# All projections of four batches moved ahead of the first attention group, and the value matmuls in halves

## What was changed

All 64 jobs now run ahead of group 0: the 16 of batch 0 before its maxima, the other 48 between them (one or two behind each of 32 maxima units). `FILL` is empty, and the groups hold no projection. The norm's scaling moves from VectorE to ScalarE, with the mean folded into a bias. The weighing of self blocks (and of the first cross block) moves from the last tile of a step to its second; that of the other seven cross blocks is cut in two halves of 256 columns, behind the second and the fourth tile. The expert weights are loaded one piece a group.

```diff
@@ -162,34 +162,28 @@
 def front_items():
 
 
-    items = [("stats", 0), ("norm", 0), split_job(0, "kc", 0, 0), ("turn", 0, 0), ("turn", 0, 1),
-             split_job(0, "q", 0), split_job(0, "k", 0), ("stats", 1), split_job(0, "qc", 0), ("norm", 1),
-             split_job(0, "kc", 0, 1), value_job(0, KS), ("turn", 1, 0), ("turn", 1, 1), value_job(0, 0),
-             ("load_self", 0), ("stats", 2), value_job(0, KS + 2), ("norm", 2), value_job(0, 2),
-             ("turn", 2, 0), ("turn", 2, 1), value_job(0, KS + 4), ("stats", 3), value_job(0, KS + 6), ("norm", 3),
-             ("turn", 3, 0), ("turn", 3, 1)]
-    beside = half_of_batch(0, 1)
-    for u in range(SELF_UNITS):
+    items = [("stats", 0), ("root", 0), ("norm", 0), split_job(0, "kc", 0, 0), split_job(0, "kc", 0, 1), value_job(0, KS),
+             value_job(0, KS + 2), ("turn", 0, 0), ("turn", 0, 1), ("stats", 1), split_job(0, "q", 0), ("root", 1),
+             split_job(0, "k", 0), ("norm", 1), split_job(0, "qc", 0), ("stats", 2), value_job(0, KS + 4), ("root", 2),
+             value_job(0, KS + 6), ("turn", 1, 0), ("turn", 1, 1), ("norm", 2), value_job(0, 0), ("load_self", 0),
+             ("stats", 3), value_job(0, 2), ("root", 3), split_job(0, "kc", 1, 0), split_job(0, "kc", 1, 1),
+             ("turn", 2, 0), ("turn", 2, 1), ("norm", 3), split_job(0, "q", 1), ("load_cross", 0), split_job(0, "k", 1),
+             split_job(0, "qc", 1), ("load_ctx", 2), ("turn", 3, 0), ("turn", 3, 1)]
+    beside = [j for b in range(1, B) for m in range(2) for j in half_of_batch(b, m)]
+    for u in range(2 * SELF_UNITS):
         items.append(("max", u))
-        if u % 3 == 2:
+        for _ in range(1 + u % 2):
             items.append(beside.pop(0))
-            if u == 5:
-                items.append(("load_cross", 0))
-    assert not beside
-    items += [("rows", 0, 0), ("load_ctx", 2), ("load_self", 1)]
-    beside = list(FRONT_OF_1)
-    for u in range(SELF_UNITS, 2 * SELF_UNITS):
-        items.append(("max", u))
-        if (u - SELF_UNITS) % 3 == 0:
-            items.append(beside.pop(0))
-            if u == SELF_UNITS + 6:
-                items.append(("load_cross", 1))
+            if items[-1] == split_job(1, "kc", 1, 1):
+                items.append(("load_ctx", 3))
+        if u == 5:
+            items.append(("load_self", 1))
+        if u == SELF_UNITS - 1:
+            items += [("rows", 0, 0), ("load_cross", 1)]
     assert not beside
     return items
 
 
-FRONT_OF_1 = [split_job(1, "q", 0), split_job(1, "k", 0), split_job(1, "kc", 0, 0), split_job(1, "qc", 0),
-              split_job(1, "kc", 0, 1), value_job(1, KS)]
 LN_STEPS = 2 * QT + ROOT_STEPS
 
 
@@ -223,13 +217,12 @@
 RAWS = 2
 
 
-FILL_STEPS = (0, 2, 4, 6, 8, 10)
-FILL_I = 1
-_places = [(n, step) for n in range(NG) for step in FILL_STEPS]
+FILL_AT = {2: GH - 1, 4: GH - 1, 6: GH - 1, 8: 0, 10: 0}
+_places = [(n, step) for n in range(NG) for step in FILL_AT]
 _chunks = [(f, c) for f, job in enumerate(FILL) for c in range(chunks_of_job(job))]
 FILL_CHUNK = dict(zip(_places, _chunks))
 FILL_DONE = {place: f for place, (f, c) in FILL_CHUNK.items() if c == chunks_of_job(FILL[f]) - 1}
-FILL_GROUPS = max(n for n, step in FILL_CHUNK) + 1
+FILL_GROUPS = max((n for n, step in FILL_CHUNK), default=-1) + 1
 
 
 def needed_by(n, kind):
@@ -364,7 +357,8 @@
         b_col = {n: sb(f"b_{n}", [P, CH]) for n in ("q", "k", "qc", "kc")}
         stats = sb("stats_a", [P, QT, 6])
         mean_var = [sb(f"mean_var_a{i}", [P, QT, 2]) for i in range(2)]
-        rstd = sb("rstd_a", [P, QT])
+        rstd = [sb(f"rstd_a{b}", [P, QT]) for b in range(B)]
+        centre = [sb(f"centre{b}", [P, QT]) for b in range(B)]
         root = sb("root_a", [P, 3, QT])
         stacks = [Stacks(ctx, nc, i) for i in range(2)]
         q_self, k_self = [t.q_self for t in stacks], [t.k_self for t in stacks]
...
@@ -519,24 +514,17 @@
                         job = FILL[FILL_DONE[n, step]]
                         store(job)
                         begun.append(job)
-                        if job == LAST_CTX[1]:
-                            reached_apart(sp, fill_ready, FILL.index(job) + 1, sp_passed)
-                            load_ctx(3)
 
             pieces = [(e, which) for e in range(E) for which in range(2)]
             for n in range(NG - 2):
                 if n:
                     store_fill(n - 1, (10,))
-                store_fill(n, (0,))
                 reached_apart(sp, scores_ready, (n * STEPS + KS) * GH, sp_passed)
                 assert needed_by(n + 2, 0) < len(begun)
                 load_stacks(0, n + 2)
-                if n < E:
-                    load_weights(*pieces.pop(0))
-                if n >= FILL_GROUPS:
+                if n == 0:
                     stored_through(sp, len(STAGED) - 1, sp_passed)
-                    for _ in range(2):
-                        load_weights(*pieces.pop(0))
+                load_weights(*pieces.pop(0))
                 store_fill(n, (2, 4, 6, 8))
                 reached_apart(sp, scores_ready, (n * STEPS + STEPS) * GH, sp_passed)
                 assert needed_by(n + 2, 1) < len(begun)
@@ -560,6 +548,7 @@
             pool.affine_select(out=ident[:, :], in_=ident[:, :], compare_op=ALU.not_equal, fill=1.0,
                                base=0, pattern=[[-1, P]], channel_multiplier=1).then_inc(consts, 1)
             pool.wait_ge(consts, 1)
+            pool.wait_ge(xn_ready, 1)
             stacks[0].set_ones(pool)
             pool.wait_ge(stacks[0].ones_set, 2 * LANES)
             pool.affine_select(out=mask_rows[0:LANE, :], in_=mask_rows[0:LANE, :], compare_op=ALU.not_equal, fill=1.0,
...
@@ -703,8 +691,10 @@
                             copy_rows(1, n)
                         if (step, i) == ROWS_AT[0] and nxt:
                             copy_rows(0, n + 1)
-                        if i == FILL_I + 1 and (n, step) in FILL_DONE:
+                        if i == 0 and (n, step) in FILL_DONE and FILL_AT[step] == 0:
                             copy_fill(FILL_DONE[n, step])
+                        if i == 0 and (n, step - 1) in FILL_DONE and FILL_AT[step - 1] == GH - 1:
+                            copy_fill(FILL_DONE[n, step - 1])
                     if step == LAG - 1 and prev:
                         copy_sums(1, n - 1)
                     if step == KS + LAG - 1:
@@ -725,9 +715,18 @@
             for item in FRONT:
                 if item == FRONT_JOBS[0]:
                     act.wait_ge(b_loaded, 16 * N_BIASES)
-                if item[0] == "norm":
+                if item[0] == "root":
                     act.wait_ge(ln_step, item[1] * LN_STEPS + 2 * QT + 1)
                     act.activation(root[:, 1, :], root[:, 0, :], ACT.Sqrt).then_inc(root_ready, 1)
+                if item[0] == "norm":
+                    b = item[1]
+                    act.wait_ge(centre_ready, b + 1)
+                    if b >= 2:
+                        act.wait_ge(front_ready, front_count(("turn", b - 2, CH - 1)))
+                    for j in range(QT):
+                        ins = act.activation(xn[b % 2][:, j, :], x_in[b][:, j, :], ACT.Identity,
+                                             bias=centre[b][:, j:j + 1], scale=rstd[b][:, j:j + 1])
+                    ins.then_inc(xn_ready, 1)
                 if item[0] == "turn":
                     act.wait_ge(front_ready, front_count(item))
                     act.activation(xnT[item[1]][:, item[2], :], front_bank(item)[:, :], ACT.Identity).then_inc(xT_copied, 1)
@@ -784,16 +783,11 @@
                     dve.bn_aggr(mv[:, j, :], stats[:, j, :]).then_inc(ln_step, 1)
                 root_input(dve, mv[:, :, 1], LN_EPS, root, ln_step, b * LN_STEPS + 2 * QT)
 
-            def norm(b):
-
-                mv = mean_var[b % 2]
-                inverse_of_root(dve, root, rstd[:, :], ln_step, b * LN_STEPS + 2 * QT + 1, root_ready, b + 1)
-                if b >= 2:
-                    dve.wait_ge(front_ready, front_count(("turn", b - 2, CH - 1)))
-                for j in range(QT):
-                    ins = dve.tensor_scalar(xn[b % 2][:, j, :], x_in[b][:, j, :], mv[:, j, 0:1], rstd[:, j:j + 1],
-                                            ALU.subtract, ALU.mult)
-                ins.then_inc(xn_ready, 1)
+            def centre_rows(b):
+
+                inverse_of_root(dve, root, rstd[b][:, :], ln_step, b * LN_STEPS + 2 * QT + 1, root_ready, b + 1)
+                dve.scalar_tensor_tensor(centre[b][:, :], mean_var[b % 2][:, :, 0], -1.0, rstd[b][:, :],
+                                         ALU.mult, ALU.mult).then_inc(centre_ready, 1)
 
             def split_low(item):
                 _, b, name, m, blk = item
...
@@ -976,11 +970,12 @@
                                     rounded(q_cross[slot][rows, h % LH, :]), start=True, stop=True)
                 ins.then_inc(scores_ready, 1)
 
-            def weigh(n, step, slot):
+            def weigh(n, step, slot, part=None):
 
```

(32 more changed lines are left out.)

## What the kernel has to compute

```python
# x: (4, 512, 256), ctx_512: (4, 1024, 128), all float32; 16 heads of 16
n = layernorm(x)
q, k, v = heads(n @ Wq + bq), heads(n @ Wk + bk), heads(n @ Wv + bv)
y = softmax(causal(q @ k.T / 4)) @ v
qc, kc, vc = heads(n @ Wcq + bcq), heads(ctx_512 @ Wck + bck), heads(ctx_512 @ Wcv + bcv)
y = y + softmax(qc @ kc.T / 4) @ vc
x = x + merge(y) @ Wp + bp
# then a mixture of 8 experts, 2 a row, on layernorm(x), added to x
```

## Baseline

| what | value |
| --- | --- |
| median of three runs (lowest, highest) | 1065.95 us (1061.19, 1075.3) |
| profiled execution, its own time and its span | 1077.03 us, 1075.3 us |
| busy in the span: TensorE, VectorE, ScalarE, GpSimd | 947.9, 610.6, 484.6, 344.0 us |
| first score matmul of group 0 | at 109.21 us |
| busy from 300 to 400 us: TensorE, VectorE, ScalarE; granted clock | 96.00, 73.54, 68.36 us; 0.98 |
| row maximum of a 512-column tile on VectorE (684 ns, overlapping), exponential of one on ScalarE | 320.8 us for 507, 289.9 us for 543 (from 145 us on) |
| a split job's high half on ScalarE, its low half on VectorE | 0.687, 0.751 us |
| normalising 256 columns on VectorE | 507 ns, sixteen times |
| last L621 (the sum of the last group) | at 728.88 us |

### One profiled run, no edit

One profiled execution on the slowest core, in us unless ns is written; L12 is line 12 of the kernel. 1 busy time (PEld: TensorE's weight loads), 2 busy tenths in 40 slices (PEclk: granted clock), 3 DMA queues, 4 the chain that ended last, 5 costly groups with the idle time before them and its releaser, 6 DMA issues. The chain is left out here.

```text
span 1075.3 us, 16713 instructions
## 1 busy us (share of the span) xinstructions
PE 947.9 (88%) x5163; PEld 475.2 (44%) x5164; DVE 610.6 (57%) x1227; ACT 484.6 (45%) x1007; POOL 344.0 (32%) x561
## 2 busy tenths in 40 slices
PE   4678999999999999999999998895737999999994
PEld 2423543333443344433434343324635666666662
DVE  5556678767777867877877776302762323323231
ACT  2111667766666766766766665642210111111110
POOL 7000242532433343334212211204001455454551
PEclk9775899998999999999988987857655999999997
DMA  7385343662554454245335333003300122222221
GB/s 250 112 225 137 100 97 106 184 148 89 135 136 102 143 149 114 72 113 130 86 103 148 76 100 94 2 1 122 137 0 15 35 48 40 48 44 44 44 44 20
DMA packets 65013, 102.00 MB, mean 95 GB/s; under 512 B 12048, under 2 KB 39440, under 8 KB 63920
## 3 DMA queue, kind: packets, MB, share of 16 engines
q1 hardware_dynamic: 55184, 90.09, 30.7%
q0 software_dynamic: 9760, 11.05, 6.2%
HBM read 63.72 MB, written 36.83 MB: 94 GB/s over the span
## 5 line engine op out<-in xcount | busy, mean ns | idle before, releaser
L754 DVE TENSOR_REDUCE neg_max<-ps_max 128x1 f32<-128x512 f32 (+3 forms) x768 | 433.6, 618 | 129.6 <-PE ps_max L866 71.1
L699 ACT ACTIVATE probs<-ps_bank 128x512 f32<-128x512 f32 (+3 forms) x768 | 373.3, 549 | 200.1 <-PE ps_bank L975 126.4
L975 PE MATMUL ps_bank<-q_cross,k_cross 50*128 50x512 f32 x512 | 207.7, 495 | 27.9 <-ACT probs L699 15.4
L866 PE MATMUL ps_max<-k_cross,q_cross 48*128 48x512 f32 x512 | 214.2, 499 | 9.3 <-DVE neg_max L754 6.1
L991 PE MATMUL ps_sum<-probs,values 128*32 128x512 f32 (+3 forms) x1536 | 198.4, 593 | 0.0
L975 PEld LDWEIGHTS ps_bank<-q_cross,k_cross 50*128 50x128 f32 x512 | 89.2, 204 | 182.9 <-ACT probs L699 133.3
L1669 PE MATMUL ps_gate<-w_gate,xT_e 128*128 x312 | 150.3, 605 | 1.1 <-ACT xT_e L1626 1.1
L1629 ACT ACTIVATE gelu<-ps_gate 128x512 f32<-128x512 f32 x39 | 23.3, 597 | 182.0 <-PE ps_gate L1669 182.0
L866 PEld LDWEIGHTS ps_max<-k_cross,q_cross 48*128 48x128 f32 x512 | 90.2, 203 | 31.4 <-DVE neg_max L754 15.7
L1647 DVE TENSOR_SCALAR y_out<-ps_y,slot_weight 128x256 f32<-128x256 f32 x39 | 18.9, 484 | 123.7 <-PE ps_y L1685 123.7
L851 PE MATMUL ps_max<-k_self,q_self 48*128 48x128 f32 (+3 forms) x256 | 83.1, 380 | 5.8 <-DVE neg_max L754 3.2
(11 more groups left out here) (219 smaller groups left out, 1056.2 us busy)
## 6 DMA issues: line engine op xcount, KB each, us to landing
k_cross<-scr_kc SPq DMA_DIRECT2D x96, 128.0 KB, 4.4
scr_kc<-w_gate SPq DMA_DIRECT2D x16, 512.0 KB, 3.1
w_gate<-in_gating_w SPq DMA_DIRECT2D x8, 1024.0 KB, 5.1
scr_v<-w_gate SPq DMA_DIRECT2D x24, 256.0 KB, 3.1
q_self<-scr_q SPq DMA_DIRECT2D x96, 64.0 KB, 2.3
k_self<-scr_k SPq DMA_DIRECT2D x96, 64.0 KB, 2.3
q_cross<-scr_qc SPq DMA_DIRECT2D x96, 64.0 KB, 2.3
values_in<-scr_v SPq DMA_DIRECT2D x16, 384.0 KB, 6.1
```

What stands on the lines that cost most here:

```text
L699: act.activation(probs[step % PROBS][:, head_at(step, i), off:T], bank("score", n, step * GH + i)[:, off:T], ACT.Exp, scale=SCALE)\
L754: dve.tensor_reduce(neg_max[kind][:, c, at:at + 1], scores, AX.X, ALU.max, negate=True).then_inc(max_done, 1)
L866: pe.matmul(take_max_bank("unit", n, u, c)[:, :], rounded(q_cross[n % 2][rows, h % LH, t * P:(t + 1) * P]), rounded(k_cross[n % 2][rows, h ...
L975: ins = pe.matmul(out[:, :], rounded(k_cross[slot][rows, h % LH, off:off + P]), rounded(q_cross[slot][rows, h % LH, :]), start=True, stop= ...
```

## On the chip

The kernel now needs 9.0% more time.

The changed kernel takes 1167.86 us (median of four runs, 1161.03 to 1183.85) against 1070.62 us beside it: a ratio of 1.0898, interval 1.0776 to 1.102. It is slower by 9%.

A forecast was written before the change was run, and what follows sets the result against it. TensorE was taken as nearly always busy in the groups, but also held by waits for ScalarE and the maxima's DMA. 1066 + 32 (front) - 37 (groups) = 1061, put at 1058 us as the front's slow stretches go; range 1018 to 1095.

The forecast's parts named there:

- The front: Ahead of group 0: the jobs added there make the first score 32 us later, with TensorE holding the full clock.
- The fill's matmuls are nearly free: In the groups: one with fill takes 38.1 us, one without 37.5 us, so the projections' matmuls cost almost nothing there.
- Groups from 38.3 to 36.0 us: All 16 groups: without fill and with halved weighing, the mean falls 2.3 us a group, 37 us in all.
- The wait of 0.28 us: Cross steps: TensorE's wait for ScalarE's exponentials goes in seven or eight steps, saving some 1.5 us a group.
- the wait for the maxima, and the clock lost by it, stay: Once a group: TensorE's 1.17 us wait for row maxima by DMA, and matmuls slowed from 0.50 to 0.79 us, remain.
- The strongest way to slower: Groups stay at 38 us as the clock falls in all; the front grows 45 us for its stores: 1110 us.

## Review

### Why the prediction was wrong

It said 1058 us, with the range 1018 to 1095, and the kernel takes 1167.86 us.

**The main cause.** The new form of the weighing (whole blocks behind the second score tile of a step instead of the fourth, cross blocks in halves) lets TensorE fall to 1.2 GHz and stay there: 362 us of the groups at a granted clock of 0.50, against 62 us before. With the weighing alone put back, and all else of the change kept, the kernel took 1072.9 us, with 68 us at 0.50, so the form costs 95 us. That the clock carries this cost, and not the matmuls themselves, is shown twice. At full clock a group in halves took 32.9 us and one in whole blocks 34.2 us, while groups in halves that had a clock of 0.55 took 49.8 and 50.0 us. And eight matmuls of no use, put where TensorE waits for the DMA of the maxima's rows, took the changed kernel from 1167.86 to 1073.83 us, with the form unchanged.

The projections have a part in it. With the new weighing put into the kernel before, whose groups still held projections, four executions took 1109.59 to 1139.66 us against 1074.5 us: the form cost 35 to 58 us there, less than the 95 us without them.

**The front: right.** The longer start was priced at 32 us. The first score came 37.7 us later, at 146.90 instead of 109.21 us. That TensorE, kept busy there, would hold the full clock came out too: ahead of the first score it was at 0.50 for some 20 us, against some 56 us before.

**"The fill's matmuls are nearly free": wrong, though it changed the sum little.** The fill is the projections in the groups. The prediction compared a group with fill (38.1 us) and one without (37.5 us). The latter had a granted clock of 0.86, with some 10 us at the lower level. At full clock a group without fill takes 34.2 us, one with fill 37.3 us; the fill costs 3.1 us. Over the ten or eleven groups that held it, that is an estimated 31 to 34 us, most of what pays for the longer front when the weighing is left as it was (1072.9 us against 1074.5 us beside it). The mean group of that kernel, 35.9 us, is close to the 36.0 us forecast for the change, but by luck: the fill gave it, which had been priced at nothing, and not the halves.

**Groups from 38.3 to 36.0 us: this is the step that failed.** The wait of 0.28 us for ScalarE in a cross step was to go with the halves, some 1.5 us a group (seven or eight such waits make 2.0 to 2.2 us). At full clock it did go: 2.46 us a cross step instead of 2.73, and 1.3 us a group. But the step held that "the wait for the maxima, and the clock lost by it, stay" as they were, a fixed price a group. They did not stay: the mean group took 41.9 us. TensorE's timeline of the changed kernel shows falls behind that wait:

```profile
248.83 0.50 PE L969 MATMUL ps_bank<-q_cross,k_cross 50*128 50x512 f32 x1 [2.47 <-DMA q_cross<-shift_rows]
...
573.31 0.49 PE L969 MATMUL ps_bank<-q_cross,k_cross 50*128 50x512 f32 x1 [2.42 <-DMA q_cross<-shift_rows]
...
617.05 0.49 PE L969 MATMUL ps_bank<-q_cross,k_cross 50*128 50x512 f32 x1 [2.10 <-DMA q_cross<-shift_rows]
```

The granted clock is at 0.50 1 to 2 us behind each (from 250.1, 574.4 and 618.7 us on). In the changed kernel this wait took 1.19 to 3.33 us in eleven groups, and ten of them lost the clock at it; in the four groups in which it was at the lower level there already, TensorE did not wait. In the kernel with the weighing put back, it was 0.29 to 0.77 us in the seven groups that kept the clock behind it, and 1.41 to 2.24 us in five of the six that lost it (0.78 us in the sixth). So the form made the wait itself longer, 22.7 us in eleven groups against 13.8 us in thirteen, and the falls more frequent. And they lasted: once down, a step in halves is 4.32 us long, TensorE shows next to no idle time, and the stretch went on for 33 us on average, up to 61 us behind this wait and 75 us from the first score on, against 9 to 10 us with whole blocks at the last tile.

**Which part of the form.** Each against the kernel before beside it: with every block whole behind the last tile 0.2% slower (1072.9 us), halves at that place 2.6% (1089.6 us), whole blocks at the early place 6.7% (1130.71 us), the self blocks alone early 2.9% (1103.16 us), and the whole form 9.0%, each to about 1%. The place costs more than the cut, and within the noise the two add up to what they cost together.

**The strongest way to slower** was told as groups that stay at 38 us for the clock and a front of 45 us, 1110 us. Its mechanism was the one that ruled; its size was too small, as it took the stretch at the lower clock from the kernel before.

**What stays open.** Why TensorE stays down so much longer with the early or cut weighing, though the profile shows it without a gap, is not shown. What stands between the score tiles bears on it: with the new weighing in the kernel before, stretches in groups that held projections lasted 3.4 to 13.7 us, and the next three, in groups without, 27.3 to 44.4 us; with 36 needless 128x128 matmuls a group, 3.5 us. Nor is it shown what all the falls come from. With the eight matmuls in the wait, two of the five that were left began with no wait ahead of them, one after TensorE had been busy for 10.49 of 10.50 us at a granted clock of 1.00.

The Trainium skill, in "TensorE: Matmul & The Clock Gate", section "HAM oscillation — how this bites in real kernels", tells of a kernel that waits for a DMA in every round of its loop and starts each round at the lower clock, and advises to arrange the work so that TensorE isn't left waiting. The ten falls at the wait for the rows agree, at waits of 1.19 to 3.33 us, and so do the 94 us that work in this wait gave back; the falls without a wait do not. The same page, section "What's actually happening", holds that activity releases the lower clock; here it was kept through a group in which TensorE was busy for 49.93 of 49.99 us, and the measurement decides.

### What to carry to other kernels

Where an engine has two clocks, price a change to its order at both, and look at how long the stretches at the lower one are: a form that was 1.3 us a group better at full clock cost 95 us in all, since the engine then spent whole groups at the lower level. Before taking the length of a stage from two samples, look at the granted clock of each: the group without fill looked as long as the one with fill only because it had lost the clock. Change one thing at a time, and then ask whether the parts act on each other: the projections and the weighing were one change here. Moving the projections cost nothing with the old weighing (1072.9 against 1074.5 us), and the new weighing cost 35 to 58 us with the projections in the groups, but 95 us without them.

### What the runs showed of the hardware that had not been expected

TensorE can be busy for a whole group by the profile and be at its lower clock: 49.93 us of 49.99 us at a mean granted clock of 0.55, for the work that takes 31.39 us at 1.00, and once 74.99 of 75.10 us at 0.50. So its busy share says nothing of its pace. The Trainium skill, "Trainium Kernel Development and Optimization", section "Performance Expectations", calls matmul busy time a bad metric for the distance to roofline, since matmuls are pipelined; this trace agrees, with the clock as a second reason.

Added work can make a kernel faster: eight needless matmuls a group, put into a wait of TensorE's, took the changed kernel from 1167.86 to 1073.83 us, and 36 a group still to 1150.33 us, with the clock at 1.00 and groups of 41.1 us.

Two halves of 256 columns one behind the other cost no more than a block of 512 at full clock (groups of 34.26 and 34.20 us). Apart, with two score tiles between them, they took 2 x 0.57 us from their start to the next tile's, against 1.00 us.
